# The gated norm's sum of squares: GpSimd's two folds replaced by three one-column products on TensorE

### Which function is being tuned?

```python
zxbcdt = jnp.einsum('bld,ed->ble', u, in_proj_w)
z, xBC, dt = jnp.split(zxbcdt, [D_INNER, D_INNER + CONV_DIM], axis=-1)   # D_INNER = 384
dt = jax.nn.softplus(dt + dt_bias)
...
xBC = jax.nn.silu(jnp.transpose(xc, (0, 2, 1)) + conv_b)                 # causal convolution of 4 taps
x, B, C = jnp.split(xBC, [D_INNER, D_INNER + NGROUPS * D_STATE], axis=-1)
...
_, ys = jax.lax.scan(step, h0, xs)
y = jnp.moveaxis(ys, 0, 1) + x * D[None, None, :, None]
y = y.reshape(b, l, D_INNER)
y = y * jax.nn.silu(z)
y = y * jax.lax.rsqrt(jnp.mean(y * y, axis=-1, keepdims=True) + EPS) * norm_w
return jnp.einsum('bld,ed->ble', y, out_proj_w)
```

### What was edited?

The two GpSimd additions over the squares and their two semaphores go. The product with ones reads the three unfolded blocks of squares and accumulates them in the same column of the bank; it waits for the squares themselves.

```diff
-        half_folded, folded = sem("half_folded"), sem("folded")
...
-            def fold(b):
-
-                if not b.here:
-                    return
-                pool.wait_ge(sq_ready, b.n + 1 + CREDIT)
-                nc.gpsimd.tensor_tensor(sq[:, b.p, 0, :], sq[:, b.p, 0, :], sq[:, b.p, 1, :], ALU.add).then_inc(half_folded, 1)
-                pool.wait_ge(half_folded, b.n + 1 + CREDIT)
-                nc.gpsimd.tensor_tensor(sq[:, b.p, 0, :], sq[:, b.p, 0, :], sq[:, b.p, 2, :], ALU.add).then_inc(folded, 1)
-
             def turn(i, r):
                 old, now = (Group(i, r, d) for d in (-1, 0))
                 for j in range(GB):
                     rstd(now.batch(j - 2) if j >= 2 else old.batch(j + 2))
                     gated(now.batch(j))
-                    fold(now.batch(j))
...
             def finish(b):
                 if not b.here:
                     return
-                pe.wait_ge(folded, b.n + 1 + CREDIT)
+                pe.wait_ge(sq_ready, b.n + 1 + CREDIT)
                 after(pe, h_ready, b.n - 1)
                 after(pe, ms_ready, b.n - 1)
-                nc.tensor.matmul(o_bk[b.p][:, D:D + 1], sq[:, b.p, 0, :], ones[:, :], start=True, stop=True).then_inc(ss_done, 1)
+                for k in range(NZ):
+                    last = nc.tensor.matmul(o_bk[b.p][:, D:D + 1], sq[:, b.p, k, :], ones[:, :], start=(k == 0), stop=(k == NZ - 1))
+                last.then_inc(ss_done, 1)
```

### Where does the old version spend its time?

The page is one execution under the profiler, slowest core; times in us unless marked ns, Lnnn a source line. Parts: engine busy times, 40 slices in busy tenths (PEclk is TensorE's granted clock), DMA queues, the critical chain, the costliest instruction groups (busy, mean ns, idle before and its releaser), DMA issues. The chain is left out here.

```text
span 5174.4 us, 94435 instructions
## 1 busy us (share of the span) xinstructions
PE 3921.4 (76%) x28446; PEld 2377.1 (46%) x28447; DVE 3297.7 (64%) x9273; ACT 2440.4 (47%) x7205; POOL 1882.2 (36%) x1787
## 2 busy tenths in 40 slices
PE   5999994343233224998499999999997779999966
PEld 2444442333233223777255455555554235555543
DVE  4777776888787684886322233333444479999966
ACT  2555554555454452776011144442111567777755
POOL 4555540111111111443377000003563137777751
PEclk9999996555555565999699999999998789999977
DMA  3555554444554434674433233333554533333334
GB/s 110 190 185 194 190 184 113 90 90 97 97 107 85 84 77 127 198 219 149 139 127 126 72 90 91 91 91 100 142 143 142 149 105 113 117 114 115 119 107 135
DMA packets 677605, 648.81 MB, mean 125 GB/s; under 512 B 135048, under 2 KB 627928, under 8 KB 675288
## 3 DMA queue, kind: packets, MB, share of 16 engines
q1 hardware_dynamic: 640472, 569.84, 38.5%
q0 software_dynamic: 36864, 75.55, 5.4%
HBM read 346.55 MB, written 286.06 MB: 122 GB/s over the span
## 5 line engine op out<-in xcount | busy, mean ns | idle before, releaser
L826 PE MATMUL p_bank<-ttt_hist,p_mkc 4*16 4x64 f32 (+14 forms) x11520 | 364.1, 291 | 725.1 <-DMA ttt_hist<-p_gout 711.0
L826 PEld LDWEIGHTS p_bank<-ttt_hist,p_mkc 4*16 4x16 f32 (+14 forms) x11520 | 356.6, 126 | 732.7 <-DMA ttt_hist<-p_gout 664.7
L1662 POOL DMA_INDIRECT ttt_hist<-s_ys,moe_idx x256 | 245.7, 960 | 854.3 <-DMA s_ys<-ttt_hist 698.3
L759 POOL TENSOR_TENSOR p_rstd<-p_varb,p_half 128x3 f32<-128x3 f32 x128 | 155.7, 1217 | 986.7 <-ACT p_varb L772 986.7
L1721 DVE TENSOR_TENSOR p_hid<-p_sil,p_bank 128x512 f32<-128x512 f32 x192 | 132.1, 688 | 588.8 <-PE p_bank L1818 556.3
L1673 ACT ACTIVATE p_sil<-p_bank 128x512 f32<-128x512 f32 x192 | 114.6, 597 | 743.6 <-PE p_bank L1809 743.6
L2498 DVE SCALAR_TENSOR_TENSOR p_u<-p_pad,p_cw,p_u 128x512 f32<-128x512 f32 x480 | 372.0, 796 | 14.9 <-ACT p_u L2395 11.3
L1784 DVE COPY ttt_hist<-p_bank 128x384 f32<-128x384 f32 x136 | 75.9, 558 | 383.2 <-PE p_bank L1835 383.2
L1818 PEld LDWEIGHTS p_bank<-p_wdn,p_hid 128*128 128x128 f32 x1536 | 244.4, 189 | 142.5 <-issue 120.5
L1818 PE MATMUL p_bank<-p_wdn,p_hid 128*128 128x192 f32 x1536 | 299.9, 339 | 0.0
L2572 PE MATMUL p_bank<-p_xt,layer_wi 128*128 128x512 f32 x512 | 254.6, 621 | 57.8 <-ACT p_u L2395 37.3
(11 more groups left out here) (429 smaller groups left out, 11041.8 us busy)
## 6 DMA issues: line engine op xcount, KB each, us to landing
p_row<-s_da SPq DMA_DIRECT2D x128, 384.0 KB, 3.6
p_h<-s_h SPq DMA_DIRECT2D x96, 384.0 KB, 3.8
s_h<-p_h SPq DMA_DIRECT2D x96, 384.0 KB, 2.9
s_xs<-p_zeros SPq DMA_DIRECT2D x16, 1632.0 KB, 13.4
ttt_hist<-s_xs SPq DMA_DIRECT2D x136, 192.0 KB, 2.4
s_ys<-ttt_hist SPq DMA_DIRECT2D x136, 192.0 KB, 2.0
s_zc<-p_zc SPq DMA_DIRECT2D x128, 192.0 KB, 1.9
s_qz<-p_qz SPq DMA_DIRECT2D x128, 192.0 KB, 2.0
```

What stands on the lines that cost most here:

```text
L826: last = nc.tensor.matmul(bk[o + kk // 2][32 * r:32 * r + C, col:col + HD], mkc[0:k, q, b, h * C:(h + 1) * C], hist[0:k, q * CB + b, h * H ...
L1662: nc.gpsimd.indirect_dma_start(out=found[i % 2][:, (2 * x + k) * GB + j, :], out_offset=None, in_=s.ys, in_offset=at(k, b)).then_inc(fetch ...
```

### What were the times without the change?

| | |
|---|---|
| median of 3 runs | 5175.47 us (5166.78 to 5178.88) |
| the profiled execution, its own time | 5176.46 us |
| its span in the profile | 5174.4 us |
| the state-space stage in the span | about 4160 to 5000 us |
| busy there, TensorE / VectorE | 762.72 / 795.42 us of 840 |
| busy there, ScalarE / GpSimd | 611.25 / 598.91 us of 840 |
| busy from 4600 to 4700 us, TensorE / VectorE | 94.54 / 99.23 us of 100 |
| granted TensorE clock from 4600 to 4700 us | 0.98 of full speed |

### What happened to the run time?

New time over old: 0.9965, so close to no change.

The changed kernel takes 5155.33 us (median of 7 runs, 5149.56 to 5162.38) against 5176.5 us (median of 7 runs, 5161.56 to 5184.61) of the kernel before on the same chip. The ratio is 0.9965, with a 95% interval of 0.9952 to 0.9978: by this ratio 18 us faster, between 11 and 25. The profiled execution took 5149.56 us and its span is 5147.5 us.

What follows compares the result with a forecast made beforehand. VectorE bounds the stage before, TensorE after: 1.8 us added against 1.4 us slack lengthens each group about 0.4 us, 12 us over 32 groups, less 2 us of hidden slack. Forecast 5186 us, range 5154 to 5211.

Steps and rivals of the forecast that it cites:

- The first step: State-space stage: VectorE is the bound, and the two additions cost it about 0.15 us per batch, near 19 us over 128.
- The second step: TensorE: four more passes per batch at 0.11 us each, 0.44 us or a little more, 1.8 us per group.
- The third step: TensorE: 1.8 us exceeds 1.4 us of slack, so it becomes the bound, each group about 0.4 us longer, 12 us over 32.
- The other side: TensorE: one-column passes hide under neighbouring products, VectorE's 19 us come through nearly whole, 5158 us; chance of faster 0.31.

### Why was the prediction wrong: TensorE had 2.1 us of room per group, not 1.4?

**Main cause of the outcome.** The prediction expected 5186 us, some 10 us more than before, and the kernel became 18 us faster. In the long middle of the stage VectorE set the pace, and GpSimd's two additions, running beside it, had made its instructions longer. Without them four batches take 24.51 us in place of 24.84, which is 9.6 us over 29 such steps. With the changed kernel's three products kept and the two additions put back as dead work, which nothing waits for but the reuse of their input two batches on, the step is 24.84 us again, and the kernel took 5171.24 us, the time of the kernel before (ratio 1.0002, 0.9993 to 1.0011). So in these steps neither what TensorE waits for nor how early the column of sums comes is part of the gain. The rest of the gain lies elsewhere: 6.0 us in the last eleven batches and 2.4 us in five long steps (25.2 to 25.4 us) that only the kernel before has. With the additions put back the five long steps stay away, too, while the end grows to 52.2 us (49.2 before, 43.2 in the changed kernel); that the whole time is so exactly the one of before is partly chance, for these two nearly cancel.

**How the additions cost, shown.** The pace of four batches, by whether the additions run and how many one-column products TensorE makes (one product without additions sums one block of squares and leaves out the other two):

| us per four batches | one product | three products |
|---|---|---|
| additions run | 24.84 (the kernel before) | 24.84 |
| no additions | 24.29 | 24.51 (the changed kernel) |

Where the additions run, VectorE's convolution tap takes 799 to 800 ns on average, without them 776 ns, and before GpSimd begins at all 749 ns. Of the scans of the kernel before three in four take 1.74 to 1.76 us, as all do without the additions. The fourth, which begins while an addition still runs, takes 1.94 us, so the mean is 1792 ns; with one product and no additions it is 1746 ns. With 15 taps in four batches that is 3.75 x 23 + 46 = 132 ns per batch, against the 138 ns that the pace gives (0.55 us / 4). Tap and scan read two tensors from SBUF. The residual, the same operation as the tap, reads one of its two from PSUM; it ran beside an addition for 0.39 of its 0.41 us and was not stretched (407 ns before, 406 after). The Trainium skill, "GPSIMD Engine Reference", section "Specifications", says that GpSimd's SBUF interfaces are shared with VectorE and that contention arises with VectorE instructions that have two SBUF inputs; by that rule tap and scan can be stretched and the residual not, and these rows agree. The other 27 ns of the tap, 776 against 749, go at least in part with the gate, which reads two tensors from SBUF as well: in the changed kernel two taps in a row take 1.56 us on average beside it and 1.48 us beside no instruction of GpSimd.

**The first step, right.** The prediction put VectorE as the bound and valued the additions at 0.15 us per batch on VectorE. Measured with TensorE left with two passes: 0.14 us (24.84 to 24.29 us per four batches).

**The second step, right.** An f32 product runs as two passes, so TensorE got four more in each batch. The prediction priced a pass of one column at 0.11 us and the four at 1.8 us per group of four batches. TensorE's turn went from 5.68 to 6.13 us, 0.45 us for four passes, 1.8 us per group; with the three products made twice, six more passes cost 0.67 us per batch. The Trainium skill, "TensorE: Matmul & The Clock Gate", section "LDWEIGHTS (loading the stationary operand)", gives a weight load as its columns divided by 1.2 in ns, an estimate of 107 ns for 128 columns; the trace's 0.11 us agrees.

**The third step, the one that failed.** It set the 1.8 us against 1.4 us of room on TensorE and concluded that TensorE becomes the bound at a group 0.4 us longer than before, 12 us in all. TensorE did become the bound: in the changed kernel its products run without a gap at 6.13 us per batch, and doubling the three products lengthened each batch by the full 0.67 us. But its room was 2.12 us per group. The 1.4 us was the sum of its listed waits in a stretch, divided by the groups, and a listed wait begins only at the modelled end of the product before it. In one group of the kernel before (4601 to 4626 us) the waits list 0.28 + 1.31 = 1.59 us, while the times from one-column product to the next are 5.68, 7.80, 5.68 and 5.68 us: 2.12 us of room. The difference can be found in the rows: without a wait the product for the mask starts 1.06 us after the output projection whose modelled length is 1.22 us, so 0.16 us before that end (0.17 us at the second wait), and the products behind the two waits run 0.11 and 0.10 us longer than elsewhere (0.49 against 0.38, 1.98 against 1.88). The prediction knew that some slack hides behind the modelled ends, but allowed 2 us for it over the whole stage; 0.7 us in each of 32 groups is some 22 us. With the measured room and the predicted 1.8 us the sum comes out as 24.84 - 2.12 + 1.8 = 24.52 us; measured 24.51. So the new bound lies 0.33 us under the old pace, not 0.4 us above it, and most of VectorE's gain comes through: of the 0.55 us per group TensorE keeps 0.22.

**What the prediction left out.** A third of the gain, 6.0 of 18.6 us in the stage, falls in the last eleven batches, where the input projections have ended and the turns are short. There GpSimd's own round of addition, addition, power (`rstd`) and gate becomes the pace for the last batches. With the additions put back in the last twelve batches alone, everything ahead of them kept the changed kernel's pace, and the end took 48.3 us; without them it takes 43.2 us. Of these 5.1 us, 0.7 fall in the first five rounds and 2.2 in the last five, where GpSimd goes from round to round with no other wait than the one for the squares. The remaining 2.2 us lie in one round between, of 5.83 us against 3.68: TensorE ran there without a gap at the lower clock, 0.50 granted, and VectorE waited 2.33 us for it. That stretch at 0.50 lasted some 14 us, against some 7 us in the changed kernel; whether the additions made it longer is not shown. The prediction called the additions off the path from the middle of the stage, where their result indeed lies ready 1.9 us or more before it is read. The theory that the end was long only because TensorE waited there for the sum fell: with dead additions everywhere TensorE waits for none, and the end took 52.2 us, two of its rounds again at TensorE's pace at 0.50 (5.94 and 5.84 us).

**The account of the stage.** 29 steps at 0.33 us make 9.6 us; the five long steps of before make about 2.4 us (25.2 to 25.4 instead of 24.84); the end makes 6.0 and the start 0.4 us: 18.4 of the 18.6 us. The wrong room turned a gain of some 10 us in the steps into a forecast loss of 10; the end and the five long steps, 8.4 us, stood in no term of the sum.

**The other side.** The strongest way named for a faster kernel, one-column passes that hide under their neighbours so that 5158 us come out, had nearly the right time by the wrong reason: no pass hides.

### What carries over to other kernels?

Measure the room of an engine that is about to take on work by the time from one of its instructions to the same instruction a turn later, in a turn with waits and in one without; the listed waits understate it where the ends are modelled. Price what runs beside the bounding engine by how much longer its instructions take there, and confirm it by putting the same work back dead, where nothing reads its result. Look at the end of a pipelined stage on its own: an engine with slack in the middle can set the pace where the heavy work of the others has run out.

### What did the runs show of the hardware that was not expected?

A GpSimd instruction that begins while one of VectorE's scans runs lasts until the scan is over: it held for the power of one column and for the addition of 128 columns. The timeline of the kernel with dead folds everywhere, near the end of the stage (VectorE's scans, GpSimd's power and fold):

```profile
4957.81 1.76 DVE L2508 TENSOR_TENSOR_SCAN p_dec<-p_row,p_eye 128x768 f32<-128x768 f32 x1
4957.95 1.97 POOL L2352 TENSOR_TENSOR p_rs<-p_ms,p_half 128x1 f32<-128x1 f32 x1 [0.68 <-DVE p_ms L2535]
...
4961.74 1.76 DVE L2508 TENSOR_TENSOR_SCAN p_dec<-p_row,p_eye 128x768 f32<-128x768 f32 x1
4961.76 2.00 POOL L2367 TENSOR_TENSOR p_fo<-p_sq 128x128 f32<-128x128 f32 x1 [0.65 <-ACT p_sq L2439]
...
4963.83 0.46 POOL L2369 TENSOR_TENSOR p_fo<-p_fo,p_sq 128x128 f32<-128x128 f32 x1
4964.24 0.55 POOL L2352 TENSOR_TENSOR p_rs<-p_ms,p_half 128x1 f32<-128x1 f32 x1
```

The power of one column takes 0.55 us alone and 1.97 us beside a scan, the fold 0.46 and 2.00 us; both end 0.26 to 0.35 us after the scan does. In the middle of the stage the power always begins under a scan and always shows about 1.9 us.

The other way round it is the scan that is longer. In the kernel before an addition that runs when a scan begins keeps its 0.91 us, and the scan takes 1.94 us instead of 1.74:

```profile
4635.70 0.91 POOL L2368 TENSOR_TENSOR p_sq<-p_sq 128x128 f32<-128x128 f32 x1
```

```profile
4636.28 1.94 DVE L2506 TENSOR_TENSOR_SCAN p_dec<-p_row,p_eye 128x768 f32<-128x768 f32 x1
```

Just ahead of each of the five long steps of the kernel before lies a stretch at the lower clock. One of them, by windows of 1 us (PE busy first, the granted clock third from the end):

```profile
4636.00:4637.00 1.00, 0.11 (x1) 0.11 (x1) 1.00 (x3) 1.00 (x3) 1.00 (x2) 1.00 0.23 74
4637.00:4638.00 1.00, 1.00 (x2) 0.48 (x3) 1.00 (x1) 1.00 (x3) 1.00 (x1) 0.51 0.98 316
```

Behind an idle time of 1.3 us TensorE was granted 0.5, the 1.2 GHz level of its two (1.2 and 2.4 GHz), for some 3 us, and the step behind it became 0.4 to 0.5 us longer. The other groups have an idle time of 1.3 us without it, and so has the kernel with one product and no additions, at 1.00 throughout the middle of the stage; why these five and no others stays open.
